# GpSimd's expert program written out, with index columns read from the table

## The chip, the cores and the metric

The kernel runs on one NeuronCore of one Trainium2 chip. The time is the device time of one execution in microseconds (us). Three runs of the kernel before gave 634.71, 634.94 and 642.0 us, with the median 634.94. A separate profiled execution took 636.36 us. Its span, from the first to the last instruction, is 634.6 us, and 1.76 us lie around it.

## What is computed

The kernel computes an attention-like scan and a mixture-of-experts layer on 2048 tokens of 512 values (4 batches of 512). The change concerns the mixture of experts alone:

```python
xe = jnp.zeros((E, CAP, D), flat.dtype).at[e_flat, pos].set(flat[tok], mode='drop')
h = relu2(jnp.einsum('ecd,ehd->ech', xe, up_w))
ye = jnp.einsum('ech,edh->ecd', h, down_w)
gathered = ye[e_flat, jnp.minimum(pos, CAP - 1)]
gathered = jnp.where(valid[:, None], gathered, 0.0) * topk_w.reshape(-1)[:, None]
routed = gathered.reshape(T, K, D).sum(axis=1).reshape(B, S, D)
```

There are E = 32 experts. Each takes up to CAP = 256 token rows, multiplies them with two weight matrices of its own (512 to 256 and 256 to 512), and its weighted results are added to the rows of the output. Each token goes to four experts.

## The kernel before

Up to about 300 us of the span the kernel runs the scan, the routing and the shared part of the layer. Every token's row, 512 values and 32 routing weights, lies then in a DRAM tensor, `rows` (named token_rows in the profile), and vector work has made two tables of indices in SBUF: `tgat` (t_gather) says which token row goes to each slot of each expert, `tscat` (t_scatter) to which row of the output its result is added. Both have 64 columns, two for each expert, for its first and its second 128 slots (the halves h = 0 and h = 1).

Then the 32 experts follow one another. Five engines work on them, each through its own in-order program, held together by semaphores:

- GpSimd (POOL) gathers and scatters. A gather of an expert is two indirect DMAs of 128 rows of 544 values each, into one of four buffers of `xe` (flat_or_gathered; expert e has buffer e mod 4). `add_result` is two indirect DMAs that add 128 rows of 512 values each to `out` (out_rows). Rows of different experts may be the same, so the scatter of an expert is issued only once that of the expert before has landed (the semaphores `s_sc`).
- SyncE (SP) loads the expert's weights, 1 MB in two DMAs, four experts ahead.
- TensorE (PE) runs a step for each e: it transposes the gathered rows of e + 1 (`turn_expert`, L466, waiting for the gather), multiplies e with its first matrix (`expert_up`, 24 matmuls) and e - 1 with its second (`expert_down`, 12 matmuls). In the profile both multiplications are L348 to L350.
- ScalarE (ACT) and VectorE (DVE) split every operand in a high and a low part. ACT also writes the scaled result `y` of e - 1 at the end of a step (L719), for which the scatter of e - 3 must have landed, since `yb` has room for two experts.

GpSimd's part of the code carries the change. `turns` runs a function `step(e, i, u)` for e from -1 to 3 written out, for e from 4 to 27 in a hardware loop with four experts a turn, and for e from 28 to 32 written out again. In the loop e is a register value. An indirect DMA here takes its column of indices from a small tile, so the columns of the expert are first copied with `copy_index` (L1176) into `gi` (gather_index) or `si` (scatter_index), two columns for each of two buffers, and the program waits for the copy. GpSimd's order is g0, g1, g2 (before the loop of steps), then g3, then in each further step e the gather of e + 3 and the scatter of e - 1: g4, a0, g5, a1, and so on, where g is a gather and a an `add_result`. A gather of e waits until TensorE has transposed e - 4 and DVE has read its slot weights, and, for the index buffer, until the gather of e - 2 has landed.

Of the kernel before, what the change touches and what calls it, by code (L numbers as in the profile page):

```python
# [9 lines left out]
I32 = mybir.dt.int32  # L10
# [8 lines left out]
E, G, TKG, K, H = 32, 8, 4, 4, 256  # L19
# [4 lines left out]
P = 128  # L24
# [4 lines left out]
NS = CAP // P  # L29
# [6 lines left out]
RAW = 4  # L36


def adaln_moe_kernel(nc, xT, kT, xrow, cond, wdec, ubon, gateT, bias, upT, downT, supT, sdownT, out):
# [3 lines left out]
    with ctx:  # L43
        def sb(name, shape, dt=FP):
            return ctx.enter_context(nc.sbuf_tensor(name, shape, dt))

        def sem(name):
            return ctx.enter_context(nc.semaphore(name))
# [35 lines left out]
        yb = sb("y", [P, 4, C])  # L84
# [56 lines left out]
        tgat = sb("t_gather", [P, NS * E], I32)  # L141
        tscat = sb("t_scatter", [P, NS * E], I32)
# [1 line left out]
        blkbig = nb.rearrange("p (g b e) -> p g b e", g=NG, e=EL)  # L144
        dblk = db[:, 2 * NS * E:2 * NS * E + NG * SB].rearrange("p (g b) -> p g b", g=NG)
        lsel = oa[:, 0, :, :].rearrange("p g (a b) -> p g a b", a=8)
        gi = sb("gather_index", [P, 2, NS], I32)
        si = sb("scatter_index", [P, 2, NS], I32)
        wx = sb("slot_weight", [P, RAW, NS])


# [32 lines left out]
        s_xg = [sem(f"s_gathered{n}") for n in range(RAW)]  # L184
# [2 lines left out]
        s_esq, s_ehh, s_ehl = sem("s_e_square"), sem("s_e_hi"), sem("s_e_lo")  # L187
        s_yd, s_y = sem("s_y_done"), sem("s_y_scaled")
        s_sc = [sem("s_scattered0"), sem("s_scattered1")]
        s_ix = sem("s_index_copied")  # L190

        s_go = sem("s_indirect_may_go")

# [3 lines left out]
        PER = RAW  # L197
# [56 lines left out]
        def turns(eng, step):  # L254

            for e in range(-1, PER):
                step(e, e // PER, e % PER)
            with eng.Fori(1, E // PER - 1) as i:
                for u in range(PER):
                    step(i * PER + u, i, u)  # L260
            for e in range(E - PER, E + 1):
                step(e, e // PER, e % PER)

        def has(e, d):

            return not isinstance(e, int) or 0 <= e + d < E
# [856 lines left out]
        @block.gpsimd  # L1123
        def _(pl):
            def store_weights(b):
                pl.wait_ge(s_w, b + 1)
                pl.dma_start(rows[b * T:(b + 1) * T, C:C + E].rearrange("(i p) e -> p i e", p=P), wsel[:, :, :]).then_inc(s_wst, 16)  # L1127


            n = [0]  # L1130

            def seq(ins):
                n[0] += 1
                ins.then_inc(s_ix, 1)
                pl.wait_ge(s_ix, n[0])

            seq(pl.memset(ident[:, :], 0.0))
            seq(pl.affine_select(out=ident[:, :], in_=ident[:, :], compare_op=ALU.not_equal, fill=1.0, base=0,
                                 pattern=[[-1, P]], channel_multiplier=1))
            seq(pl.memset(ones[:, :], 1.0))  # L1140
            seq(pl.affine_select(out=lower[:, :], in_=ones[:, :], compare_op=ALU.is_gt, fill=0.0, base=0,
                                 pattern=[[1, P]], channel_multiplier=-1))
            seq(pl.iota(iota[:, :], pattern=[[1, E]], base=0, channel_multiplier=0, allow_small_or_imprecise_dtypes=True))
            seq(pl.iota(expert16[:, :], pattern=[[1, E]], base=0, channel_multiplier=0, allow_small_or_imprecise_dtypes=True))
            seq(pl.iota(tid[:, :], pattern=[[P, B * NI]], base=1, channel_multiplier=1, allow_small_or_imprecise_dtypes=True))
            seq(pl.iota(slot[:, :], pattern=[[P, NS]], base=NTOK + 1, channel_multiplier=1, allow_small_or_imprecise_dtypes=True))
            seq(pl.iota(iota16[:, :, :], pattern=[[1, SA], [0, EL]], base=0, channel_multiplier=0, allow_small_or_imprecise_dtypes=True))


            seq(pl.memset(msk[:, :, :], 0.0))  # L1150
            seq(pl.affine_select(out=msk[:, :, :], in_=msk[:, :, :], compare_op=ALU.not_equal, fill=1.0, base=0,
                                 pattern=[[-1, EL], [-EL, P // EL]], channel_multiplier=1))
            for half in (8, 4, 2):
                seq(pl.tensor_tensor(msk[:, :, 0:half], msk[:, :, 0:half], msk[:, :, half:2 * half], ALU.add))
            seq(pl.tensor_tensor(blk[:, :, None], msk[:, :, 0:1], msk[:, :, 1:2], ALU.add))

            seq(pl.tensor_copy(sel[:, :, :], blk[:, :, None].to_broadcast([P, EL, NS])))
            seq(pl.affine_select(out=sel[:, :, :], in_=sel[:, :, :], compare_op=ALU.is_ge, fill=0.0, base=0,
                                 pattern=[[0, EL], [-P // NS, NS]], channel_multiplier=1))
            seq(pl.affine_select(out=sel[:, :, :], in_=sel[:, :, :], compare_op=ALU.is_gt, fill=0.0, base=P // NS,  # L1160
                                 pattern=[[0, EL], [P // NS, NS]], channel_multiplier=-1))

            seq(pl.memset(low8[:, :, :], 1.0))
            seq(pl.affine_select(out=low8[:, :, :], in_=low8[:, :, :], compare_op=ALU.is_ge, fill=0.0, base=0,
                                 pattern=[[-P // NS, NS], [-8, 8]], channel_multiplier=1))
            seq(pl.affine_select(out=low8[:, :, :], in_=low8[:, :, :], compare_op=ALU.is_gt, fill=0.0, base=8,
                                 pattern=[[P // NS, NS], [8, 8]], channel_multiplier=-1))
            seq(pl.tensor_tensor(low[:, :], low8[:, 0, :], low8[:, 1, :], ALU.add))
            pl.sem_inc(s_cst, 1)
            base = n[0]  # L1170
            pl.memset(hq[:, :, :], 0.0).then_inc(s_zero, 1)
            for b in range(B):
                store_weights(b)

            def copy_index(dst, src, at, count):
                pl.tensor_copy(dst, src[:, bass.ds(at, NS)]).then_inc(s_ix, 1)  # L1176
                pl.wait_ge(s_ix, count)

            def gather(e, i, u, count):

                if not (isinstance(e, int) and e < RAW):
                    pl.wait_ge(s_tr, 2 * (e - RAW) + 2)
                    pl.wait_ge(s_wx, e - RAW + 1)
                if not (isinstance(e, int) and e < 2):
                    pl.wait_ge(s_xg[(u - 2) % RAW], (i + (u - 2) // RAW + 1) * 32)
                copy_index(gi[:, u % 2, :], tgat, e * NS, count)
                pl.sem_inc(s_go, 1)
                for h in range(NS):
                    pl.indirect_dma_start(xe[:, u, h, :], None, rows[:, :],  # L1189
                                          bass.IndirectOffsetOnAxis(ap=gi[:, u % 2, h:h + 1], axis=0)).then_inc(s_xg[u], 16)  # L1190

            def add_result(e, i, u, count):

                if not (isinstance(e, int) and e < 1):
                    pl.wait_ge(s_sc[(u - 1) % 2], (2 * (i + (u - 1) // PER) + ((u - 1) % PER) // 2 + 1) * 32)
                copy_index(si[:, u % 2, :], tscat, e * NS, count)
                for h in range(NS):
                    pl.wait_ge(s_y, 2 * e + h + 1)
                    pl.sem_inc(s_go, 1)
                    pl.indirect_dma_start(out[:, :], bass.IndirectOffsetOnAxis(ap=si[:, u % 2, h:h + 1], axis=0),  # L1200
                                          yb[:, 2 * (u % 2) + h, :], None, compute_op=ALU.add).then_inc(s_sc[u % 2], 16)

            pl.wait_ge(s_tab, 1)
            pl.wait_ge(s_flo, NT)
            pl.wait_ge(s_wst, 16 * B)
            for x in (0, 1):
                pl.wait_ge(s_rowd[x], 16 * NI * B // 2)
            for e in range(RAW - 1):
                gather(e, 0, e, base + e + 1)
            for i in range(NI):  # L1210
                pl.wait_ge(s_out[i], 16 * B)
            pl.wait_ge(s_zst, 16)


            def step(e, i, u):
                if isinstance(e, int):
                    done = base + RAW - 1 + max(0, min(e, E - 3)) + max(0, e - 1)
                else:
                    done = e * 2 + (base + 2)
                if has(e, 3) and not (isinstance(e, int) and e < 0):  # L1220
                    gather(e + 3, i + (u + 3) // PER, (u + 3) % PER, done + 1)
                    done = done + 1
                if has(e, -1):
                    add_result(e - 1, i + (u - 1) // PER, (u - 1) % PER, done + 1)

            turns(pl, step)
            for x in (0, 1):
                pl.wait_ge(s_sc[x], 32 * E // 2)

# [33 lines left out]
```

## Time and profile before

| | us |
|---|---|
| median of three runs | 634.94 |
| the profiled execution | 636.36 |
| its span | 634.6 |
| busy: PE, DVE, ACT, POOL | 461.1, 418.4, 348.3, 209.0 |
| from the first scatter (a0) to the last (a31) | 330.90 to 623.66 |

A row of the timeline gives the start, the length, the engine, the line, the operation, the tiles, and in brackets how long the engine had been idle and what ended that. On POOL the length of a DMA_INDIRECT is the time in which GpSimd makes its descriptors; the transfer lands some us later. In the chain of work that ended last, a row that begins with DMA is a transfer from the start of its issue to its landing. PEclk is the granted TensorE clock as a share of full speed (2.4 GHz).

### The profile page before, as it was taken

Reading aid. Unit: us, or ns where it says so; the run is one execution under the profiler, and the core shown is the slowest. Engines: PE = TensorE matmul, PEld = TensorE weight load, DVE = VectorE, ACT = ScalarE, POOL = GpSimd, SP = SyncE. Lnnn points to the kernel's source line nnn. Section 1 sums busy time; section 2 is a strip of 40 time slices with the busy share of each in tenths; the row PEclk is TensorE's granted clock in tenths of the full one; section 3 lists DMA queues with packets and bytes.
Section 4 is the critical chain, followed back from the end, with each engine's and each line's share of the span. In section 5 each row is a group of like instructions: output and inputs, shape, how many; then the busy total and the mean of one; then the engine's idle time right before and its main releaser. Section 6 shows DMA issues by size and latency. Waiting matters only on the chain.

```text
span 634.6 us, 8023 instructions
## 1 busy us (share of the span) xinstructions
PE 461.1 (73%) x2428; PEld 384.2 (61%) x2428; DVE 418.4 (66%) x763; ACT 348.3 (55%) x520; POOL 209.0 (33%) x223
## 2 busy tenths in 40 slices
PE   0035938877798779899998667877876779669940
PEld 0023725655685557678887666766775768659830
DVE  6999699996999798955387354454644654554600
ACT  5655727735674746344377466464844665566620
POOL 3000000000000000000445476667656766676542
PEclk9997988968799889999999789788977899889975
DMA  8312112322123300074489888899989889987654
GB/s 266 106 63 73 60 54 94 122 98 85 38 99 123 110 5 1 34 279 157 106 292 235 222 189 232 192 246 246 206 209 251 198 219 235 246 205 159 92 65 61
DMA packets 37370, 94.79 MB, mean 149 GB/s; under 512 B 5024, under 2 KB 5152, under 8 KB 37344
## 3 DMA queue, kind: packets, MB, share of 16 engines
q0 software_dynamic: 14464, 34.87, 29.4%
q1 hardware_dynamic: 20288, 55.33, 25.0%
q10 hardware_dynamic: 2592, 4.28, 1.9%
q8 instruction: 12, 0.20, 0.1%
q14 instruction: 14, 0.11, 0.1%
HBM read 68.51 MB, written 25.95 MB: 149 GB/s over the span
## 4 chain that ended last, share of the span: by engine, by line
DVE 28%; DMA 23%; PE 22%; issue 13%; POOL 6%; ACT 5%; SPq 1%; POOLq 1%; DVEq 0%; ACTq 0%
DMA out_rows<-y,scatter_index 15%; PE bank L348 7%; PE bank L349 6%; PE bank L350 6%; DMA flat_or_gathered<-token_rows,gather_index 6%; DVE work L836 5%; DVE work L839 4%; POOL out_rows L1200 4%; DVE work L788 3%; PE bank L466 2%; DVE h_lo L881 2%; DVE work L852 2%; DVE work L843 2%; DMA work<-kT 1%; DVE parts L876 1%
## 5 line engine op out<-in xcount | busy, mean ns | idle before, releaser
L1200 POOL DMA_INDIRECT out_rows<-y,scatter_index x64 | 108.9, 1702 | 39.1 <-ACT y L719 14.8
L1127 POOL DMA_DIRECT2D token_rows<-r_weight x4 | 3.3, 824 | 275.8 <-DVE r_weight L993 275.8
L466 PE MATMUL bank<-ident,flat_or_gathered 128*128 128x128 f32 x256 | 42.7, 321 | 58.3 <-DMA flat_or_gathered<-token_rows,gather_index 57.8
L1189 POOL DMA_INDIRECT flat_or_gathered<-token_rows,gather_index x64 | 68.9, 1076 | 37.0 <-POOL gather_index L1176 26.8
L466 PEld LDWEIGHTS bank<-ident,flat_or_gathered 128*128 128x128 f32 x256 | 35.0, 165 | 67.9 <-issue 63.9
L1080 DVE TENSOR_TENSOR parts<-work,parts 128x1024 fp32r<-128x1024 f32 x32 | 39.4, 1230 | 55.0 <-ACT parts L680 55.0
L348 PE MATMUL bank<-shared_down,h_hi 128*128 128x512 f32 x128 | 53.8, 420 | 23.1 <-DVE h_lo L881 23.1
L719 ACT ACTIVATE y<-bank,slot_weight 128x512 f32<-128x512 f32 x64 | 43.7, 688 | 36.1 <-PE bank L350 19.1
L348 PE MATMUL bank<-parts,shared_up 128*128 128x512 f32 x128 | 55.4, 432 | 10.0 <-ACT h_relu L619 7.5
L349 PE MATMUL bank<-parts,shared_up 128*128 128x512 f32 x128 | 53.6, 419 | 0.0
L350 PE MATMUL bank<-parts,shared_up 128*128 128x512 f32 x128 | 53.4, 417 | 0.0
L348 PE MATMUL bank<-parts,h_hi 128*128 128x512 f32 x128 | 50.8, 397 | 2.5 <-ACT y L719 2.5
L349 PE MATMUL bank<-shared_down,h_hi 128*128 128x512 f32 x128 | 52.3, 408 | 0.0
L350 PE MATMUL bank<-shared_down,h_lo 128*128 128x512 f32 x128 | 52.1, 407 | 0.0
L349 PE MATMUL bank<-parts,h_hi 128*128 128x512 f32 x128 | 50.9, 397 | 0.0
L350 PE MATMUL bank<-parts,h_lo 128*128 128x512 f32 x128 | 50.5, 395 | 0.0
L1092 DVE CAST h_hi<-h_square 128x512 fp32r<-128x512 f32 x32 | 14.8, 464 | 52.9 <-PE bank L350 49.8
L701 ACT ACTIVATE h_relu<-bank 128x512 f32<-128x512 f32 x32 | 19.1, 598 | 53.1 <-PE bank L350 53.1
L348 PE MATMUL bank<-parts,gate_hi 128*32 128x512 f32 x16 | 8.0, 500 | 53.0 <-DVE parts L876 53.0
L348 PEld LDWEIGHTS bank<-shared_down,h_hi 128*128 128x128 f32 x128 | 25.5, 200 | 31.3 <-DVE h_lo L881 26.0
L348 PE MATMUL bank<-shared_up,parts 128*128 128x256 f32 x128 | 41.9, 327 | 0.0
L1085 DVE TENSOR_TENSOR parts<-work,parts 128x1024 fp32r<-128x1024 f32 x32 | 39.0, 1220 | 2.0 <-ACT parts L685 2.0
(174 smaller groups left out, 1328.7 us busy)
## 6 DMA issues: line engine op xcount, KB each, us to landing
work<-upT SPq DMA_DIRECT2D x32, 512.0 KB, 6.5
work<-downT SPq DMA_DIRECT2D x32, 512.0 KB, 5.6
work<-kT SPq DMA_DIRECT2D x16, 256.0 KB, 3.1
work<-xT SPq DMA_DIRECT2D x16, 256.0 KB, 3.8
token_rows<-rows_out ACTq DMA_DIRECT2D x16, 256.0 KB, 2.0
y<-xrow SPq DMA_DIRECT2D x16, 256.0 KB, 4.7
out_rows<-y SPq DMA_DIRECT2D x16, 256.0 KB, 3.5
y<-sdownT SPq DMA_DIRECT2D x4, 512.0 KB, 5.2
```

Of the source, the lines that this page charges most:

```text
L348: pe.matmul(dst, lhs[0], rhs[0], start=first, stop=False)
L349: pe.matmul(dst, lhs[0], rhs[1], start=False, stop=False)
L350: return pe.matmul(dst, lhs[1], rhs[0], start=False, stop=last)
L466: ins = pe.transpose(tbank[n][:, o:o + P], xe[:, u, h, c * P:(c + 1) * P], ident[:, :])
L701: act.activation(hr[:, :], ring[u % 2][:, :], ACT.Relu).then_inc(s_free, 1)
L719: act.activation(yb[:, 2 * (u % 2) + h, :], ybank[h][:, :], ACT.Copy, scale=wx[:, u, h:h + 1]).then_inc(s_y, 1)
L836: return dve.tensor_tensor_scan(dst, decay(n), src, 0.0, ALU.mult, ALU.add)
L839: return link(dve.tensor_tensor_scan(x[:, ::-1], decay(n), x[:, ::-1], 0.0, ALU.mult, ALU.add))
L1080: dve.tensor_tensor(parts[u % 2][:, 1, 0:UPW], raw[:, u, 0:UPW], parts[u % 2][:, 0, 0:UPW].bitcast(FP), ALU.subtract).then_inc(s_upl, 1)
L1085: dve.tensor_tensor(parts[u % 2][:, 1, UPW:UPW + DNW], raw[:, u, UPW:UPW + DNW], parts[u % 2][:, 0, UPW:UPW + DNW].bitcast(FP), ALU.subtra ...
L1189: pl.indirect_dma_start(xe[:, u, h, :], None, rows[:, :], bass.IndirectOffsetOnAxis(ap=gi[:, u % 2, h:h + 1], axis=0)).then_inc(s_xg[u], 16)
L1200: pl.indirect_dma_start(out[:, :], bass.IndirectOffsetOnAxis(ap=si[:, u % 2, h:h + 1], axis=0), yb[:, 2 * (u % 2) + h, :], None, compute_o ...
```

## The change

The hardware loop and the copies are taken out of GpSimd's program. All 32 experts are written out, so that e is a number, and every indirect DMA reads its one column of indices straight from `tgat` or `tscat`. The two index tiles are gone, and with them the wait for the gather of e - 2. No other engine's program changes. The order of gathers and scatters is given by a plain loop over e.

```diff
-            def copy_index(dst, src, at, count):
-                pl.tensor_copy(dst, src[:, bass.ds(at, NS)]).then_inc(s_ix, 1)
-                pl.wait_ge(s_ix, count)
-
-            def gather(e, i, u, count):
-
-                if not (isinstance(e, int) and e < RAW):
+            def gather(e):
+
+                i, u = divmod(e, RAW)
+                if e >= RAW:
                     pl.wait_ge(s_tr, 2 * (e - RAW) + 2)
                     pl.wait_ge(s_wx, e - RAW + 1)
-                if not (isinstance(e, int) and e < 2):
-                    pl.wait_ge(s_xg[(u - 2) % RAW], (i + (u - 2) // RAW + 1) * 32)
-                copy_index(gi[:, u % 2, :], tgat, e * NS, count)
                 pl.sem_inc(s_go, 1)
                 for h in range(NS):
                     pl.indirect_dma_start(xe[:, u, h, :], None, rows[:, :],
-                                          bass.IndirectOffsetOnAxis(ap=gi[:, u % 2, h:h + 1], axis=0)).then_inc(s_xg[u], 16)
-
-            def add_result(e, i, u, count):
-
-                if not (isinstance(e, int) and e < 1):
-                    pl.wait_ge(s_sc[(u - 1) % 2], (2 * (i + (u - 1) // PER) + ((u - 1) % PER) // 2 + 1) * 32)
-                copy_index(si[:, u % 2, :], tscat, e * NS, count)
+                                          bass.IndirectOffsetOnAxis(ap=tgat[:, e * NS + h:e * NS + h + 1], axis=0)).then_inc(s_xg[u], 16)
+
+            def add_result(e):
+
+                x = e % 2
+                if e >= 1:
+                    pl.wait_ge(s_sc[1 - x], 32 * ((e + 1) // 2))
                 for h in range(NS):
                     pl.wait_ge(s_y, 2 * e + h + 1)
                     pl.sem_inc(s_go, 1)
-                    pl.indirect_dma_start(out[:, :], bass.IndirectOffsetOnAxis(ap=si[:, u % 2, h:h + 1], axis=0),
-                                          yb[:, 2 * (u % 2) + h, :], None, compute_op=ALU.add).then_inc(s_sc[u % 2], 16)
+                    pl.indirect_dma_start(out[:, :], bass.IndirectOffsetOnAxis(ap=tscat[:, e * NS + h:e * NS + h + 1], axis=0),
+                                          yb[:, 2 * x + h, :], None, compute_op=ALU.add).then_inc(s_sc[x], 16)
...
             for e in range(RAW - 1):
-                gather(e, 0, e, base + e + 1)
+                gather(e)
             for i in range(NI):
                 pl.wait_ge(s_out[i], 16 * B)
             pl.wait_ge(s_zst, 16)
 
 
-            def step(e, i, u):
-                if isinstance(e, int):
-                    done = base + RAW - 1 + max(0, min(e, E - 3)) + max(0, e - 1)
-                else:
-                    done = e * 2 + (base + 2)
-                if has(e, 3) and not (isinstance(e, int) and e < 0):
-                    gather(e + 3, i + (u + 3) // PER, (u + 3) % PER, done + 1)
-                    done = done + 1
-                if has(e, -1):
-                    add_result(e - 1, i + (u - 1) // PER, (u - 1) % PER, done + 1)
-
-            turns(pl, step)
+            for e in range(E):
+                if e + RAW - 1 < E:
+                    gather(e + RAW - 1)
+                add_result(e)
```

GpSimd's program before, from the gather of expert 3 (the row that waits for s_out0 to s_out3) to the scatter of expert 1. Rows L1189 are the two halves of a gather, rows L1200 those of a scatter:

```order
L1176 COPY gather_index<-t_gather 128x2 [waits s_out3,s_zero_stored,s_out2,s_gathered1,s_out1,s_out0]
L1189 DMA flat_or_gathered<-token_rows,gather_index 128x544 [waits s_index_copied]
L1189 DMA flat_or_gathered<-token_rows,gather_index 128x544
L1176 COPY gather_index<-t_gather 128x2 [waits s_gathered2,s_slot_weight,s_transposed]
L1189 DMA flat_or_gathered<-token_rows,gather_index 128x544 [waits s_index_copied]
L1189 DMA flat_or_gathered<-token_rows,gather_index 128x544
L1176 COPY scatter_index<-t_scatter 128x2
L1200 DMA out_rows<-y,scatter_index 2304x512 [waits s_index_copied,s_y_scaled]
L1200 DMA out_rows<-y,scatter_index 2304x512 [waits s_y_scaled]
L1176 COPY gather_index<-t_gather 128x2 [waits s_gathered3,s_slot_weight,s_transposed]
L1189 DMA flat_or_gathered<-token_rows,gather_index 128x544 [waits s_index_copied]
L1189 DMA flat_or_gathered<-token_rows,gather_index 128x544
```

The same place in the changed program, again from the gather of expert 3 on (L1180 is the gather, L1191 the scatter):

```order
L1180 DMA flat_or_gathered<-token_rows,t_gather 128x544 [waits s_out3,s_zero_stored,s_out2,s_out0,s_out1]
L1180 DMA flat_or_gathered<-token_rows,t_gather 128x544
L1191 DMA out_rows<-y,t_scatter 2304x512 [waits s_y_scaled] x2
L1180 DMA flat_or_gathered<-token_rows,t_gather 128x544 [waits s_transposed,s_slot_weight]
L1180 DMA flat_or_gathered<-token_rows,t_gather 128x544
L1191 DMA out_rows<-y,t_scatter 2304x512 [waits s_scattered0,s_y_scaled]
L1191 DMA out_rows<-y,t_scatter 2304x512 [waits s_y_scaled]
```

Before, two gathers (g3 and g4) stand ahead of the first scatter a0; now one (g3) does, and g4 comes behind a0. The order before was g3, g4, a0, g5, a1; it is g3, a0, g4, a1, g5 now, and so on to the end.

## Rows read from the trace of the kernel before

**Rows 1.** The page: busy time of each engine, then the DMA share in 40 slices.
```profile
PE 461.1 (73%) x2428; PEld 384.2 (61%) x2428; DVE 418.4 (66%) x763; ACT 348.3 (55%) x520; POOL 209.0 (33%) x223
...
DMA  8312112322123300074489888899989889987654
```

**Rows 2.** Waits, from 340 to 590 us: us in total, times, longest us.
```profile
PE bank L466 <- DMA flat_or_gathered<-token_rows,gather_index: 56.3, 16, 6.1
...
POOL scatter_index L1176 <- DMA out_rows<-y,scatter_index: 26.5, 17, 3.7
POOL flat_or_gathered L1189 <- POOL gather_index L1176: 21.9, 26, 0.8
...
POOL out_rows L1200 <- POOL scatter_index L1176: 13.7, 15, 0.9
```

**Rows 3.** Timeline of POOL: the first scatter, a stretch in mid-way, the end.
```profile
330.90 1.62 POOL L1200 DMA_INDIRECT out_rows<-y,scatter_index  x1 [1.45 <-ACT y L719]
...
504.78 1.03 POOL L1189 DMA_INDIRECT flat_or_gathered<-token_rows,gather_index  x1 [0.84 <-POOL gather_index L1176]
506.15 0.98 POOL L1189 DMA_INDIRECT flat_or_gathered<-token_rows,gather_index  x1 [0.34 <-issue]
508.65 0.18 POOL L1176 COPY scatter_index<-t_scatter 128x2 int32 x1 [1.53 <-DMA out_rows<-y,scatter_index]
509.75 1.62 POOL L1200 DMA_INDIRECT out_rows<-y,scatter_index  x1 [0.91 <-POOL scatter_index L1176]
511.68 1.65 POOL L1200 DMA_INDIRECT out_rows<-y,scatter_index  x1 [0.30 <-issue]
...
514.37 1.02 POOL L1189 DMA_INDIRECT flat_or_gathered<-token_rows,gather_index  x1 [0.85 <-POOL gather_index L1176]
...
607.89 1.56 POOL L1200 DMA_INDIRECT out_rows<-y,scatter_index  x1 [0.82 <-ACT y L719]
...
623.66 1.56 POOL L1200 DMA_INDIRECT out_rows<-y,scatter_index  x1 [0.82 <-POOL scatter_index L1176]
```

**Rows 4.** Timeline of PE: the transposes of experts 12, 21 and 22.
```profile
416.32 1.40 PE L466 MATMUL bank<-ident,flat_or_gathered 128*128 128x128 f32 x8 [2.05 <-DMA flat_or_gathered<-token_rows,gather_index]
...
503.46 1.94 PE L466 MATMUL bank<-ident,flat_or_gathered 128*128 128x128 f32 x8 [3.64 <-DMA flat_or_gathered<-token_rows,gather_index]
512.52 1.03 PE L466 MATMUL bank<-ident,flat_or_gathered 128*128 128x128 f32 x8
```

**Rows 5.** Timeline of ACT: the first half of y of experts 10, 19 and 20.
```profile
423.26 0.69 ACT L719 ACTIVATE y<-bank,slot_weight 128x512 f32<-128x512 f32 x1 [0.18 <-PE bank L350]
...
511.36 0.69 ACT L719 ACTIVATE y<-bank,slot_weight 128x512 f32<-128x512 f32 x1
...
517.85 0.69 ACT L719 ACTIVATE y<-bank,slot_weight 128x512 f32<-128x512 f32 x1
```

**Rows 6.** The chain that ended last: transfers, from start of issue to landing.
```profile
361.18 5.79 DMA flat_or_gathered<-token_rows,gather_index
...
428.66 8.03 DMA flat_or_gathered<-token_rows,gather_index
...
496.25 6.96 DMA flat_or_gathered<-token_rows,gather_index
...
609.76 5.01 DMA out_rows<-y,scatter_index
```

**Rows 7.** DMA issues, from 340 to 590 us: times, median us from issue to landing.
```profile
out_rows<-y,scatter_index POOLq DMA_INDIRECT x52, 5.4
flat_or_gathered<-token_rows,gather_index POOLq DMA_INDIRECT x52, 5.9
```

**Rows 8.** Timeline: a DMA of POOL that waits directly for DVE.
```profile
159.29 0.23 DVE L993 TENSOR_SCALAR r_weight<-r_weight 128x128 f32<-128x128 f32 x1
...
159.83 0.80 POOL L1127 DMA_DIRECT2D token_rows<-r_weight  x1 [66.14 <-DVE r_weight L993]
```

**Rows 9.** Windows: length, busy PE, PEld, DVE, ACT, POOL, PEclk, DMA share, GB/s.
```profile
412.80:591.20 178.40, 139.93 (x843) 126.52 (x841) 93.58 (x136) 106.47 (x154) 119.88 (x114) 0.89 0.90 218
```

More of the change, by code:

```diff
@@ L146, in adaln_moe_kernel @@
         lsel = oa[:, 0, :, :].rearrange("p g (a b) -> p g a b", a=8)
-        gi = sb("gather_index", [P, 2, NS], I32)
-        si = sb("scatter_index", [P, 2, NS], I32)
         wx = sb("slot_weight", [P, RAW, NS])
@@ L189, in adaln_moe_kernel @@
         s_sc = [sem("s_scattered0"), sem("s_scattered1")]
-        s_ix = sem("s_index_copied")
+        s_ix = sem("s_constant_made")
         s_go = sem("s_indirect_may_go")
@@ L1169, in _ @@
             pl.sem_inc(s_cst, 1)
-            base = n[0]
             pl.memset(hq[:, :, :], 0.0).then_inc(s_zero, 1)
```

## The prediction

> **What bounds the kernel now.** The page comes first. TensorE is the busiest engine with 461.1 us of 634.6, but no engine is full, and the last row shows that the DMA engines are at 8 to 9 tenths once the experts run, from about 325 us on [rows 1]. So I read the waits of that stretch. TensorE's are nearly all one: 56.3 us, 16 times, on the landing of a gather [rows 2]. A step of TensorE takes 9.06 us when it begins after such a wait (503.46 to 512.52) [rows 4]; at full clock the same place of the next step comes 6.5 us later (y at 511.36 and 517.85) [rows 5]. The experts come every (607.89 - 330.90) / 29 = 9.55 us, counted from scatter a0 to a29 [rows 3]. TensorE is thus held by GpSimd.
>
> What holds GpSimd? It waits 26.5 us for scatters to land, and 21.9 and 13.7 us behind its own index copies [rows 2]. Its timeline gives the chain of the scatters: the copy starts when the scatter before has landed (508.65), the first half follows 1.10 us later, the second 1.93 us after that (511.68), and that one lands a median 5.4 us after its issue [rows 3, 7]. That is 8.4 us at the median, and more wherever weights and gathers come along. GpSimd's own program takes about as much: from one gather to the next, 504.78 to 514.37, pass 9.59 us, of which only 1.53 are a wait for a landing [rows 3]. Before, then, the bound changes between the scatter's landing and GpSimd's program, and the gathers, which stand in that same program, come late for TensorE.
>
> **What the change removes.** 64 copies with their waits. In the chain of scatters the 1.10 us from landing to issue become the time from a semaphore to a DMA without a copy. The only such case in the trace is L1127: VectorE ends at 159.52, the DMA starts at 159.83, 0.31 us [rows 8]. I take 0.31, so 0.79 us are saved per scatter; the other bound is that the dispatch stays as slow as behind a copy (0.91), which leaves a saving of 0.2. Between a scatter's second half and the gather's first lie 514.37 - 511.68 = 2.69 us, of which a DMA alone behind a DMA would need 1.93, as between the halves of the scatter: 0.76 saved, to which I give the lower bound of nothing should the copy be covered. Together GpSimd's program loses 1.5 us an expert, and were nothing else touched, the experts would come about every 8.7 us. The wait for the gather of e - 2 goes too; with a gather landing in 5.9 us and the next but one due 19 us later it is worth nothing. The loop's register instructions lie inside these gaps. Reading a column with a longer partition stride should leave the descriptor time (0.98 and 1.62 us) as it is.
>
> **What it moves.** The order listing shows what the words "written out" don't: each gather now stands one scatter later. Before, g(e+4) came behind a(e-1); now it comes behind a(e). The gather itself has its buffer free early in both, so this buys nothing, and it makes a loop with less slack. Followed in events: a(e) is issued; behind it g(e+4); when that lands TensorE transposes e+4, finishes step e+3, which ends with the second product of e+2; ScalarE writes y(e+2); and only then can a(e+2) go. That whole way now has to pass in two experts; before it had three. Its length:
>
> - a(e) first half to second: 1.93 [rows 3]
> - second half to g(e+4) without a copy: 1.93 (as above)
> - gather's first half to second: 506.15 - 504.78 = 1.37 [rows 3]
> - landing to TensorE: 496.25 + 6.96 = 503.21 to 503.46, 0.25 [rows 4, 6]
> - y: 0.69 [rows 5]; from its end to the scatter: 0.31 [rows 8]
>
> 6.48 us in all, plus two terms that vary. The gather from its second issue to its landing: the chain shows 5.79 to 8.03, the median of all is 5.9 [rows 6, 7]. I take 6.1, near the median, since landings that nobody waited for count too. From the first transpose of an expert to the start of y of the expert two before: 517.85 - 512.52 = 5.33 at full clock, 511.36 - 503.46 = 7.90 after a wait of 3.64, and 423.26 - 416.32 = 6.94 after one of 2.05 [rows 4, 5]. The transposes show the clock's level: 1.03 us at 2.4 GHz, 1.94 at 1.2 GHz, and 1.40 in between. In the new kernel TensorE would wait before each step some 9.7 - 6.5 = 3.2 us, so I take 6.94.
>
> So two experts take 6.48 + 6.1 + 6.94 = 19.52 us, one takes 9.76: slightly more than the 9.55 of before. The copies' gain is taken back by the order.
>
> **The sum.** a0 starts 0.5 us sooner (330.4). The loop holds through a29, whose y hangs on the last gather: 330.4 + 29 x 9.76 = 613.4, against 607.89, +5.5. The last two scatters only follow each other: 1.93 + 5.01 + 0.31 = 7.25 each [rows 3, 6, 8], 14.5 us where 607.89 to 623.66 are 15.8, -1.3. Everything before a0 stays. That is +4.2 on the span, 638.8 us, and 640.6 with the 1.76 around it. The profiled execution lay 1.4 above the median of the runs, so I expect **639 us**.
>
> At this pace nothing else comes late: SyncE loads weights four experts ahead, and y(e) waits for the landing of a(e-2), two experts back. Behind a(e)'s waits on GpSimd's queue stands now g(e+4), and TensorE waits for it; that is the price just counted.
>
> **A rule against the row.** A gather takes a median 5.9 us to land [rows 7]. The Trainium skill (DMA: Bandwidth & Descriptors, the section Anatomy of one DMA — SWDGE (gpsimd) path) fits a DMA issued from GpSimd by 2.0 us plus its bytes over 436 GB/s. For half a gather, 128 x 544 x 4 bytes, this would be an estimated 2.6 us, and the loop (6.48 + 2.6 + 6.94) / 2 = 8.0 us an expert, so the order would cost nothing and the kernel be clearly faster. No landing in these rows agrees; the transfers queue behind the scatter and the weights.
>
> **The rivals.**
>
> *A, the loop doesn't bind, faster.* If the gathers land as the quickest of the chain (5.79) and TensorE keeps its clock (5.33), the loop is (6.48 + 5.79 + 5.33) / 2 = 8.80 us. TensorE would wait 8.8 - 6.5 = 2.3 us a step, more than the wait of 2.05 that already showed a lower clock, which speaks against it; for it speaks that the chain of scatters becomes 1.93 + 5.4 + 0.31 = 7.6 at the median. The DMA engines allow it barely: 0.90 of 178.40 us for 19 experts are 8.45 us each [rows 9]. a29 comes at 330.4 + 29 x 8.80 = 585.6, -22.3, less 1.3: 611 us. It decides, that is passes 2%, from 9.17 us an expert down. The skill's fit would lead here.
>
> *B, the loop binds harder, slower.* One mechanism: the gathers, queued behind the scatter on a DMA system at 0.90, land as those TensorE waits for today, 6.96 us, and each step starts at 1.2 GHz since each has its wait. (6.48 + 6.96 + 6.94) / 2 = 10.19 gives a29 at 625.9 and 652 us; with 7.90 for TensorE it is 10.67 and 666. It passes 2% from 10.05 us on. For it: every expert would now wait, where before 16 waits were shared by 26. Against: lower traffic per us when the pace falls.
>
> *C, nothing on the path changes.* If the DMA engines themselves set the pace, at 0.90 busy with gaps that can't be filled, neither copies nor order count: 635 us. Against it: GpSimd's own copies stand in its waits with 21.9 and 13.7 us [rows 2], and no transfer runs ahead that a later issue would not delay.
>
> **How the numbers follow.** The forecast has 0.46, C 0.10, A 0.18 and B 0.26. The forecast and C end within 2%, about what a measurement of this kernel can tell from no change: same 0.56, faster 0.18, slower 0.26. The forecast's own range is 9.4 to 10.0 us an expert, 629 to 646. The range over the cases is 615 to 656: half of A lies below and under half of B above.
>
> **What would show it.** In the changed trace: no COPY on POOL between DMAs, the gap in front of a scatter that waited near 0.3 us, a program of GpSimd that is idle for longer; each gather issued right behind a scatter and TensorE waiting for it in nearly every step, 2.5 to 3.5 us each, instead of in 16 of 26; the interval of scatters 9.4 to 10.0; last scatters 7.3 apart. The prediction is wrong if scatters follow each other at landing plus 0.3 with y long ready (A), or if transposes take 1.94 us in all steps and landings 7 (B). If the gap in front of a waiting DMA stays at 0.9 us, the price of the copy was mis-sized.

## The result, and the profile after

The changed kernel takes 654.62 us (median of 4 runs, 651.43 to 656.34). Beside it the kernel before took 635.5. The ratio is 1.027, with a 95% interval of 1.019 to 1.035. The profiled execution took 655.86 us, its span is 654.1. Ratios leave out executions more than 1.5% above the fastest of their kernel, so they are not exactly the quotients of the medians given. The kernel is slower by 2.7%; that it is slower is clear, that it is so by more than 2% is not, since the interval reaches down to 1.9%. Run again on another chip it had a ratio of 1.023 (1.014 to 1.033).

The waits from 340 to 590 us, answering to [rows 2]: us in total, times, longest us.

```profile
PE bank L464 <- DMA flat_or_gathered<-token_rows,t_gather: 67.2, 23, 6.6
...
POOL out_rows L1191 <- ACT y L717: 51.7, 12, 5.4
...
POOL out_rows L1191 <- DMA out_rows<-y,t_scatter: 40.0, 12, 5.7
```

The copies are gone, and TensorE waits longer for gathers than before: 67.2 us in 23 waits, where it was 56.3 in 16. GpSimd has long waits that [rows 2] does not show, for y. By this view they end every second scatter's wait; the others still wait for the scatter before.

The window of [rows 9] in the changed kernel, with the same columns:

```profile
412.80:591.20 178.40, 129.46 (x749) 115.92 (x748) 84.73 (x121) 97.23 (x139) 98.65 (x69) 0.87 0.79 202
```

The DMA share fell from 0.90 to 0.79: the transfers are not what is full. Yet a scatter lands later than before, a median 7.0 us after its issue, where [rows 7] has 5.4 (the same view, DMA issues from 340 to 590 us):

```profile
out_rows<-y,t_scatter POOLq DMA_INDIRECT x48, 7.0
```

Now one turn of the loop that the prediction followed, from scatter a12 over gather g16, transpose T16 and y14 to scatter a14. First GpSimd's timeline:

```profile
453.99 1.62 POOL L1191 DMA_INDIRECT out_rows<-y,t_scatter  x1 [4.51 <-ACT y L717]
455.92 2.26 POOL L1191 DMA_INDIRECT out_rows<-y,t_scatter  x1 [0.31 <-PE bank L464]
458.48 1.01 POOL L1180 DMA_INDIRECT flat_or_gathered<-token_rows,t_gather  x1 [0.30 <-issue]
459.80 0.98 POOL L1180 DMA_INDIRECT flat_or_gathered<-token_rows,t_gather  x1 [0.30 <-issue]
463.62 2.30 POOL L1191 DMA_INDIRECT out_rows<-y,t_scatter  x1 [2.84 <-DMA out_rows<-y,t_scatter]
...
474.82 1.62 POOL L1191 DMA_INDIRECT out_rows<-y,t_scatter  x1 [4.41 <-ACT y L717]
```

Then, from the chain that ended last, the gather from its second issue to its landing:

```profile
459.80 5.80 DMA flat_or_gathered<-token_rows,t_gather
```

and from the timelines of PE and ACT the transpose of expert 15, then T16, which this landing releases, and the y at its end:

```profile
454.80 1.07 PE L464 MATMUL bank<-ident,flat_or_gathered 128*128 128x128 f32 x8 [1.01 <-DMA flat_or_gathered<-token_rows,t_gather]
...
465.82 1.94 PE L464 MATMUL bank<-ident,flat_or_gathered 128*128 128x128 f32 x8 [4.33 <-DMA flat_or_gathered<-token_rows,t_gather]
...
473.30 0.69 ACT L717 ACTIVATE y<-bank,slot_weight 128x512 f32<-128x512 f32 x1 [0.18 <-PE bank L348]
```

The turn takes 474.82 - 453.99 = 20.83 us for two experts. Its pieces: 1.93, 2.56 from the scatter's second half to the gather, 1.32, 5.80 to the landing, 0.22, 7.48 to y, 0.69, and 0.83 from y to the scatter. GpSimd stands idle for 4.41 us before a14.

The scatter between, a13, is nearly as late. Its second half is issued at 466.23 and lands 6.9 us later, at 473.14 in the trace (DMA issues from 466 to 466.5 us):

```profile
out_rows<-y,t_scatter POOLq DMA_INDIRECT x1, 6.9
```

y14 ends at 473.99, only 0.85 us behind that landing. So two chains run side by side: the loop over two experts, and the chain in which every scatter waits for the one before. Without any wait for y, a14 would have started about 0.83 us sooner, and the turn would still have taken 20.0 us.

Over all, a0 starts at 328.99, a29 at 627.15, so an expert takes (627.15 - 328.99) / 29 = 10.28 us, where it was 9.55. The starts and landings in the two traces split these means, for the 29 intervals, as follows:

| us, mean from a0 to a29 | before | changed |
|---|---|---|
| first half of a scatter to its second | 1.97 | 2.17 |
| second half to its landing | 6.12 | 6.87 |
| landing to the next scatter | 1.46 | 1.24 |
| of this, y ends that much later than the landing | 0 | 0.37 |
| an expert | 9.55 | 10.28 |

From a10 on, y ends last before every second scatter; of a3 to a9, each starts 0.85 us after a landing. The waits view names y for some of these too (a4 and a6), where a y that this scatter does not wait for ended just then.

The end of GpSimd's timeline:

```profile
627.15 1.57 POOL L1191 DMA_INDIRECT out_rows<-y,t_scatter  x1 [3.83 <-ACT y L717]
...
635.17 1.55 POOL L1191 DMA_INDIRECT out_rows<-y,t_scatter  x1 [4.58 <-ACT y L717]
...
643.09 1.55 POOL L1191 DMA_INDIRECT out_rows<-y,t_scatter  x1 [4.51 <-DMA out_rows<-y,t_scatter]
```

The last two scatters follow at 8.02 and 7.92 us, 15.94 in all, where it was 15.77 [rows 3]: nothing was gained there.

### The profile page after: what moved, and what is told of

It reads as the page before. It is cut to its first block, busy times and chain, and to the rows that moved or that the text cites. A ratio compares the mean times of both kernels' runs of the same rounds, so it can differ in the third digit from the quotient of the medians.

```text
span 654.1 us, 7737 instructions
## 1 busy us (share of the span) xinstructions
PE 466.1 (71%) x2428; PEld 387.1 (59%) x2428; DVE 419.5 (64%) x763; ACT 349.4 (53%) x520; POOL 191.8 (29%) x159
## 4 chain that ended last, share of the span: by engine, by line
DVE 28%; DMA 23%; PE 21%; issue 11%; POOL 9%; ACT 5%; SPq 1%; DVEq 0%; POOLq 0%; ACTq 0%
DMA flat_or_gathered<-token_rows,t_gather 15%; POOL out_rows L1191 6%; DMA out_rows<-y,t_scatter 6%; PE bank L346 6%; PE bank L347 6%; PE bank L348 6%; DVE work L834 5%; DVE work L837 4%; PE bank L464 4%; DVE work L786 3%; POOL flat_or_gathered L1180 3%; DVE h_lo L879 2%; DVE work L850 2%; DVE work L841 2%; DVE parts L874 1%
## 5 line engine op out<-in xcount | busy, mean ns | idle before, releaser
L1191 POOL DMA_INDIRECT out_rows<-y,t_scatter x64 | 118.4, 1849 | 130.6 <-ACT y L717 71.2
L464 PE MATMUL bank<-ident,flat_or_gathered 128*128 128x128 f32 x256 | 44.8, 332 | 76.6 <-DMA flat_or_gathered<-token_rows,t_gather 76.0
L1180 POOL DMA_INDIRECT flat_or_gathered<-token_rows,t_gather x64 | 64.1, 1001 | 46.7 <-issue 18.9
L1078 DVE TENSOR_TENSOR parts<-work,parts 128x1024 fp32r<-128x1024 f32 x32 | 39.2, 1224 | 53.6 <-ACT parts L678 53.6
L346 PE MATMUL bank<-shared_down,h_hi 128*128 128x512 f32 x128 | 53.2, 416 | 22.4 <-DVE h_lo L879 22.4
L347 PE MATMUL bank<-shared_down,h_hi 128*128 128x512 f32 x128 | 51.5, 403 | 0.0
L346 PE MATMUL bank<-shared_up,parts 128*128 128x256 f32 x128 | 46.3, 362 | 0.0
L690 ACT ACTIVATE xt<-bank 128x512 fp32r<-128x512 f32 x32 | 18.7, 596 | 48.0 <-PE bank L464 48.0
```

The source lines that it names most:

```text
L346: pe.matmul(dst, lhs[0], rhs[0], start=first, stop=False)
L347: pe.matmul(dst, lhs[0], rhs[1], start=False, stop=False)
L464: ins = pe.transpose(tbank[n][:, o:o + P], xe[:, u, h, c * P:(c + 1) * P], ident[:, :])
L1078: dve.tensor_tensor(parts[u % 2][:, 1, 0:UPW], raw[:, u, 0:UPW], parts[u % 2][:, 0, 0:UPW].bitcast(FP), ALU.subtract).then_inc(s_upl, 1)
L1180: pl.indirect_dma_start(xe[:, u, h, :], None, rows[:, :], bass.IndirectOffsetOnAxis(ap=tgat[:, e * NS + h:e * NS + h + 1], axis=0)).then_i ...
```

## Experiments

Each kernel is a small edit of the changed one unless said. Ratios are to the kernel before on the same chip, with a 95% interval. The medians of before on the three chips used were 639.8 (e1, e2, e3, e6), 642.9 (e4, e5, e7, e8) and 643.6 us (e9, and the changed kernel again).

### The old order, without copies (e1)

```diff
+            gather(RAW - 1)
             for e in range(E):
-                if e + RAW - 1 < E:
-                    gather(e + RAW - 1)
+                if e + RAW < E:
+                    gather(e + RAW)
                 add_result(e)
```

> The changed kernel with the order of before put back: g3, g4, a0, g5, a1. Still written out, still no copies. Order theory (each gather one scatter later closes a loop over two experts, and that is the whole loss): the loop has three experts again, the chain of scatters sets the pace at 1.93 + about 6 + 0.85 = 8.8 us or a little more, scatters follow each other every 8.8 to 9.2 us, and the time is 615 to 626 us, below both kernels. Rival (the order is harmless; reading the index column straight from the wide table, or the written-out program, costs): it stays at 650 to 656 us.

Measured: 622.14 us, ratio 0.979 (0.969 to 0.990). Written out and without copies, but in the old order, the kernel is some 2% faster than before; the new order takes that away and more than as much again. One move of one call, with nothing else touched, makes 4.4 to 4.8% of the kernel before, about 30 us. The chain of waits now runs from scatter to scatter:

```profile
443.13 6.00 DMA out_rows<-y,t_scatter
...
449.15 0.04 POOLq L1190
449.19 0.58 issue
449.76 0.02 POOLq L1190
449.78 0.19 issue
449.98 0.42 POOL out_rows L1191
```

A landing at 449.13, the next scatter at 449.98: 0.85 us, with 0.58 of it between two instructions of GpSimd's queue (POOLq). That is the price of dispatch that the prediction took as 0.31.

An expert takes (595.59 - 329.68) / 29 = 9.17 us here, from a0 to a29. The same split as above gives 1.98 + 6.32 + 0.86: no scatter from a1 on waits for y at all. Of the 1.11 us an expert that the new order costs against this kernel, 0.37 is the wait for y, 0.55 a later landing of the scatters and 0.19 the longer first part. That the order brings the later landings is shown by this edit, and again by e2 against e3 (7.11 and 6.35 us); by what way it does is not.

### The new order, with copies (e2), and the old order with copies, written out (e3)

Both have back in `gather`, after its waits (and alike, for `tscat`, in `add_result`):

```diff
+                if e >= 2:
+                    pl.wait_ge(s_xg[(u - 2) % RAW], ((e - 2) // RAW + 1) * 32)
+                copy_index(gi[:, u % 2, :], tgat, e * NS)
```

and e3 has e1's order as well.

> The changed kernel's order (g3, a0, g4, a1) with the index copies and their waits put back, written out. Order theory: the copy in front of each gather, about 0.76 us, stands in the loop of two experts, so 0.4 us an expert more than in the changed kernel: 664 to 674 us. Rival (the missing copies cost, not the order): about 635 us.

Measured: 663.16 us, ratio 1.044 (1.033 to 1.055), just under the expected window. The new order with the copies and the waits of before, written out, costs 4.4% against the kernel before, and 5.3% against e3, from which it differs by the order alone.

> The kernel before with GpSimd's program written out and nothing else: copies kept, order kept. Order theory: as before, 631 to 637 us, with up to 0.1 us an expert gained where the loop's register instructions stood. Rival (a written-out program is what costs): 650 us or more.

Measured: 637.41 us, ratio 0.991 (0.984 to 0.998). That is 0.4 above the expected window, on a chip where the kernel before took 639.8. Writing out the program costs nothing, and may be worth a little under 1%. With e1 and e2 this parts the change in three: written out -0.9%, no copies about -1.2% in the old order, order +4.4 to +5.3%.

### One more later (e7)

```diff
             for e in range(E):
+                add_result(e)
                 if e + RAW - 1 < E:
                     gather(e + RAW - 1)
-                add_result(e)
```

> The changed kernel with every gather one more scatter later: g0, g1, g2, a0, g3, a1, g4. The loop from a scatter over the gather behind it, TensorE and y to a scatter then has a single expert. Loop theory: its length, 1.93 + 2.2 + 1.3 + 5.3 + 7.5 + 0.69 + 0.83 = about 19.8 us, passes once for each expert; scatters every 19 to 21 us and 900 to 960 us. Rival (a gather one later costs a fixed amount, some 20 to 30 us in all, as with the change): 670 to 690 us.

Measured: 945.72 us, ratio 1.477 (1.460 to 1.493). GpSimd's timeline of two experts in a row:

```profile
452.38 1.62 POOL L1191 DMA_INDIRECT out_rows<-y,t_scatter  x1 [13.77 <-ACT y L717]
...
472.68 1.62 POOL L1191 DMA_INDIRECT out_rows<-y,t_scatter  x1 [13.57 <-ACT y L717]
```

An expert takes 20.30 us. This is the same loop, of about 20 us, as in the changed kernel (20.83), now passed for each expert instead of each second one, and here y ends last before every scatter. It shows that the loop is a floor: its length divided by the experts in it, and not a fixed delay. With three experts in it (e1) the floor lies below the chain of scatters and no longer matters. With two, in the changed kernel, the two lie about 1 us a turn apart.

### One more earlier (e6)

```diff
+            gather(RAW - 1)
+            gather(RAW)
             for e in range(E):
-                if e + RAW - 1 < E:
-                    gather(e + RAW - 1)
+                if e + RAW + 1 < E:
+                    gather(e + RAW + 1)
                 add_result(e)
```

> No copies, written out, and each gather one scatter earlier than before: g3, g4, g5, a0, g6, a1. Order theory: the loop has four experts, gathers no longer end any wait of TensorE for long, the chain of scatters and the DMA engines set the pace; within 5 us of the kernel with the old order, 612 to 626 us. If the gathers were still late in the old order, it gains 5 us or more on it. Rival (order harmless): like the changed kernel, 650 to 656.

Measured: 637.79 us, ratio 1.003 (0.999 to 1.008). I missed this one: it was to be as fast as e1 and is 16 us slower, although no wait of TensorE for a gather is left among the long ones of the waits from 340 to 590 us:

```profile
DVE parts L1078 <- ACT parts L678: 128.2, 26, 5.4
ACT y L717 <- DMA out_rows<-y,t_scatter: 112.0, 26, 4.8
```

ScalarE now waits in each step for a scatter to land, before it writes y into the buffer that this scatter frees. Everything behind that on ScalarE, the splitting of the weights and with it SyncE's loads, starts at that landing. From the chain and from SyncE's timeline:

```profile
404.22 6.71 DMA out_rows<-y,t_scatter
```

```profile
406.18 0.33 SPq L339 DMA_DIRECT2D work<-downT  x1
...
406.70 0.33 SPq L337 DMA_DIRECT2D work<-upT  x1
```

Both weight loads of an expert, 1 MB, go out 2 us after the scatter's second half, in every step. The scatter lands in 6.7 us, and in the other steps of the chain from 345 to 570 us in 6.5 to 7.3; at the end of the kernel before, alone, it takes 5.01 [rows 6]. The split is 1.92 + 6.85 + 0.85 = 9.63 us an expert (rounded), where e1 has 1.98 + 6.32 + 0.86: the whole difference is the landing. A likely reason is that the weight loads now meet each scatter. The Trainium skill (DMA: Bandwidth & Descriptors, the part Issuing engines are not separate DMA queues) says that DMAs started by different engines run on the same 16 DMA engines and interleave. The rows agree with that in so far as the landing is later where the loads follow 2 us behind; that the loads cause the difference was not tried by itself.

### The dispatch of an indirect DMA (e4, e5, e9)

e4 and e5 leave out `pl.sem_inc(s_go, 1)` in front of the gathers and of each scatter, e4 in the new order, e5 in the old.

> The changed kernel without the two increments of the semaphore s_indirect_may_go (nobody waits for it) that stand between a wait and its indirect DMA. Dispatch theory (a wait followed by an increment and a DMA takes 0.83 us, a wait followed by the DMA alone 0.31 as at the routing weights' store): the gap from the end of y to the scatter falls from 0.83 to about 0.31, the loop over two experts is 0.52 us shorter, 0.26 an expert: 645 to 649 us. Rival (0.83 us is what an indirect DMA needs behind any wait): gap 0.8 us, 651 to 656 us.

Measured: 651.05 us, ratio 1.016 (1.005 to 1.026), 5 to 7 us less than the changed kernel by the ratios, inside the noise of both. At the first scatter, which waits for y alone, the gap behind y is 0.28 us, but at nearly all later ones it stays 0.80. Behind a landing it is 0.27, where it was 0.85. So the rival held for y and not for landings. The chain of scatters became some 0.6 us an expert shorter, and the pace only went from 10.28 to 10.15 us: the mean wait for y grew from 0.37 to 0.71. This is the loop's floor again.

> The same without the increments, with the order of before put back and no copies. Here the chain of scatters sets the pace and has one such gap for each expert. Dispatch theory: 0.5 us off each of 31 intervals, 604 to 612 us. Rival: 620 to 624 us, as with the old order alone.

Measured: 606.64 us, ratio 0.946 (0.938 to 0.954). This is the fastest of all. Here the dispatch theory held: 15.5 us less than e1 (on another chip, whose kernel before was 3 us slower). The gap in front of the scatter, on the chain:

```profile
446.17 0.02 POOLq L1177
446.18 0.22 issue
446.40 2.33 POOL out_rows L1189
```

From the queue's first step to the scatter pass 0.23 us, where e1 had 0.83; from the landing itself, at 446.13 in the trace, it is 0.27, where e1 had 0.85. It is what I had called 0.31 in the prediction, and the interval of scatters, 8.70 us, is the one that the prediction names for a change without a new order.

Why not behind y in e4? There the wait that ends last is that for y, written second. e9 is e4 with the two waits in the other order:

```diff
-                if e >= 1:
-                    pl.wait_ge(s_sc[1 - x], 32 * ((e + 1) // 2))
                 for h in range(NS):
                     pl.wait_ge(s_y, 2 * e + h + 1)
+                    if e >= 1 and h == 0:
+                        pl.wait_ge(s_sc[1 - x], 32 * ((e + 1) // 2))
```

> The changed kernel's order, without the increments, and with the wait for y put ahead of the wait for the scatter before. Without the increments alone the gap behind y stayed 0.80 us, while in the old order the gap behind a landing fell to 0.24. Theory: what decides is which of the two waits ends last. The one written first lets the DMA start 0.24 us after it ends, the one written last only 0.8 us after; so the gap behind y becomes about 0.25, the loop 0.55 us shorter, 0.28 an expert, 8 us less than without the increments alone: 640 to 645 us. Rival (in this order the gap is 0.8 whatever comes first): 648 to 653 us.

Measured: 663.47 us, ratio 1.038 (1.027 to 1.050). The gap behaved as the theory said, from the end of y at 459.11 to the scatter at 459.38, and behind a landing, whose wait now stands second, it is 0.79. The time did not: it lies above the windows of the theory and of the rival. From the chain:

```profile
442.37 7.78 DMA flat_or_gathered<-token_rows,t_gather
...
458.42 0.70 ACT y L717
459.11 0.27 issue
459.38 1.14 POOL out_rows L1189
...
465.00 7.66 DMA flat_or_gathered<-token_rows,t_gather
```

The gather that closes the loop now lands 7.7 us after its second issue, where it took 5.80. What the dispatch saved, and more, is given back in the landing. Two gathers and two scatters follow each other closely in each turn (scatters at 436.82 and 444.41, then not before 459.38), so the transfers come in a heap and then pause. Which of them delays the gather was not tried.

> The changed kernel once more, beside the others on one chip. All theories: 650 to 657 us, scatters 10.3 us apart; its distance to the run without the increments (651 on another chip) should be no more than a few us.

Measured: 656.19 us, so e9 is 7 us slower than the changed kernel on the same chip. The profiled execution was the longest of the five, 663.53 us, and its scatters lie 10.57 us apart and not 10.3: 2.24 + 7.30 + 1.03, with only 0.15 for y. So how much of the pace is the loop and how much the chain of scatters changes from one execution to another.

### DVE beside the descriptors (e8)

In the loop above the second half of the scatter takes GpSimd 2.26 us and not 1.6. DVE's timeline of that place:

```profile
455.50 1.23 DVE L1078 TENSOR_TENSOR parts<-work,parts 128x1024 fp32r<-128x1024 f32 x1 [1.87 <-ACT parts L678]
...
456.64 1.22 DVE L1083 TENSOR_TENSOR parts<-work,parts 128x1024 fp32r<-128x1024 f32 x1
```

e8 cuts both to 8 columns:

```diff
-                dve.tensor_tensor(parts[u % 2][:, 1, 0:UPW], raw[:, u, 0:UPW],
-                                  parts[u % 2][:, 0, 0:UPW].bitcast(FP), ALU.subtract).then_inc(s_upl, 1)
+                dve.tensor_tensor(parts[u % 2][:, 1, 0:8], raw[:, u, 0:8],
+                                  parts[u % 2][:, 0, 0:8].bitcast(FP), ALU.subtract).then_inc(s_upl, 1)
...
```

> The changed kernel, with DVE's two subtractions of 128 x 1024 for each expert (the low parts of the weights) cut to 8 columns; the rest of the low parts is left out. Collision theory (GpSimd makes its descriptors slower while DVE runs one of these, 2.26 us instead of 1.6 for the second half of every other scatter): no scatter over 2 us, the way from that half to the gather back at 1.9 from 2.5, the loop 0.6 us shorter, 643 to 648 us. Rival (the long descriptor times come from full DMA rings or the traffic): they stay at 2.2, and the time at 651 to 656.

Measured: 653.69 us, ratio 1.021 (1.009 to 1.033), which is the rival's window, though the descriptors went as the collision theory said. The page's groups of the two kernels, first the changed one, then e8:

```profile
L1191 POOL DMA_INDIRECT out_rows<-y,t_scatter x64 | 118.4, 1849 | 130.6 <-ACT y L717 71.2
```

```profile
L1191 POOL DMA_INDIRECT out_rows<-y,t_scatter x64 | 102.4, 1599 | 141.6 <-DMA out_rows<-y,t_scatter 68.0
```

The collision is real: without DVE's long subtractions a scatter's descriptors take 1.60 us on average, not 1.85. The Trainium skill (GPSIMD Engine Reference, Specifications) names it: GpSimd's way to SBUF is shared with VectorE, with contention when a DVE instruction has two SBUF inputs, as these have. But the scatters are still 10.17 us apart, where they were 10.28: of 0.63 us a turn of two experts 0.22 came back, some 3 us in all, which is too little to see in the measured time. The gathers do not land later for it (median 5.7 us from issue to landing, where the changed kernel has 5.9). The two page lines show where the rest goes in part: the largest idle time before a scatter is now ended by a landing and no longer by y. The split is 1.93 + 6.83 + 1.40, with 0.53 for y, so a landing still comes last before most scatters, and where y does, it is later behind the landing than before. With two chains so close, easing one lets the other bind.

## Why the prediction was right or wrong

**The meaning of the move: right, but it is half of what binds.** The gather comes one scatter later, the loop over two experts closes, and its events are those that the prediction lists, with TensorE waiting in 23 of the steps (before 16). e1, e7 and e4 show it. What the prediction did not count on is the chain of scatters beside it. Rival A puts it at 1.93 + 5.4 + 0.31 = 7.6 us; it measures 2.17 + 6.87 and 0.87 to the next scatter, 9.9 us an expert, by itself more than the forecast's 9.76. Of the 1.11 us that the order costs against e1, the wait for y is a third.

**The outcome: rival B, slower, with 0.26, and not the forecast of no change.** 639 us was expected, 654.6 came, inside the stated range. B gave 652 at 10.19 us an expert; 10.28 was measured. That it came so near is in part luck, since other terms than B's made it up.

**The steps that failed are terms of the loop's sum.** Against 19.52 us for two experts the turn from a12 takes 20.83 (the mean over the 29 is 2 x 10.28 = 20.56):

- "In the chain of scatters ... I take 0.31, so 0.79 us are saved": 0.83 to 0.86 us. The other bound that the text names, a saving of 0.2, was the true one. L1127 was a poor row to go by: it has a single wait in front of its DMA and no semaphore increment between them. Behind a landing the increment makes the difference (e5); behind y, written second, the gap stays 0.80 without it (e4). +0.52 a turn. The same mistake is in the tail, where 1.3 us were to be gained: the gap there is 0.81 and not 0.31, and the landings take 5.33 and 5.25 us and not 5.01, so that 0.2 were lost.
- "second half to g(e+4) without a copy: 1.93": 2.56 in this turn, since GpSimd's descriptors meet DVE's subtractions. +0.63. Taken away in e8 it gave back a third of that.
- "I take 6.94" for the way to y: 7.48 here. Each gather of the loop that binds ends a wait of over 4 us at TensorE, so it starts at 1.2 GHz (its transposes take 1.94 us). The prediction had spread the waits evenly, 3.2 us a step; they come in turns, 4.33 and 1.01. +0.54.
- "I take 6.1" for the landing: 5.80 here. -0.30.

Two small terms, 1.32 and 0.22 where 1.37 and 0.25 were taken, make the rest of the 1.31 us. Outside the loop, a0 came 1.91 us sooner than before, where 0.5 was counted: g4 no longer stands ahead of it, and y0 was ready earlier.

B's own mechanism was half right: TensorE's slow start is in it, its slow landings (6.96) are not. Rival A needed gathers that land as they do, a TensorE at full clock and a short chain of scatters. The last two fail.

**What the copies are worth** was foretold as 8.7 us an expert "were nothing else touched". e1 has 9.17, and e5, where the dispatch really is short, has 8.70.

**C fell.** The DMA share went from 0.90 down to 0.79 while the time rose, and e1 and e5 are faster than before with the same transfers.

## What to carry over

When a loop is written out anew, list the order of the instructions before and after on the engine that issues transfers, since a queue that runs in order turns the place of a call into a loop over several engines: divide the length of that loop by the number of items in it, and compare with the present pace. Work out every other chain at the new pace as well: if two lie within a microsecond, easing one gains little. Take the price of a wait from a row with the same instructions between wait and issue. And do not count a shorter issue as a gain before the transfer's landing has been measured with it, as e9 shows.

The better version here is e5: no copies, the old order and no idle increments, 5.4% under the kernel before.

## What was not expected

- An increment of a semaphore that nobody waits for, standing between a wait and an indirect DMA, costs 0.6 us per scatter on the path (0.85 to 0.27 behind a landing), in all 15 us of e1's 622.
- Without it, the gap still depends on which of two waits ends last: 0.27 and 0.28 us when it is the one written first (e5, e9), 0.80 when it is the second (e4).
- In the new order the scatters land later, 6.87 us after their second half on average, where e1 has 6.32; the cause is open.
- Gathers issued earlier than needed (e6) made the kernel 16 us slower than e1, with every step locked to the landing of a scatter.
